# Cross attention front: x in four transfers, four context blocks scaled ahead of the token copies, token codes through uint8

### What does this kernel compute?

```python
def fake_quant(x, scale, zp):
    q = jnp.clip(jnp.round(x / scale + zp), 0, 255)
    return (q - zp) * scale
# x (16, 32, 512), ctx_4096 (16, 512, 512), fp32; scales 8/255, zero points 128
x = x + jnp.matmul(fake_quant(_layernorm(x), x1_scale, x1_zp),
                   fake_quant(ctx_4096, x2_scale, x2_zp))
...   # then L0 attention (4 bit weights), L0 ffn (sign weights), L1 cross attention, L1 attention, L1 ffn
```

### What was edited?

The four scalars, the two rope tables and the causal mask are requested by ScalarE and not by SyncE, and x comes in four transfers with a semaphore each. ScalarE scales context blocks 0 to 3 before it copies the transposed token tiles. The ring `cq` has four buffers, and VectorE waits for a free one before the clip and not between clip and rounding. A token tile is scaled straight into uint8, which rounds and clips in the conversion, and 128 is subtracted on the way back to fp32: two passes and the row sum where there were three and the row sum. The context blocks are clipped and rounded as before.

```diff
+NCQ = 4
+FIRST = 4
...
-        cq = [view(CC * D, F16).rearrange("p (c d) -> p c d", c=CC) for _ in range(2)]
+        cq = [view(CC * D, F16).rearrange("p (c d) -> p c d", c=CC) for _ in range(NCQ)]
+        xu = view(TT * D, U8).rearrange("p (t d) -> p t d", t=TT)
...
         @block.sync
         def _(sp):
-            for i, n in enumerate(["x1_scale", "x2_scale", "x1_zp", "x2_zp"]):
-                sp.dma_start(sc[:, i:i + 1], A["L0_xattn_" + n].rearrange("(a o) -> a o", a=1).partition_broadcast(P)).then_inc(s["scal_loaded"], 16)
-            sp.dma_start(x[:], A["x"].rearrange("b s d -> (b s) d").rearrange("(t p) d -> p t d", p=P)).then_inc(s["x_loaded"], 16)
-            sp.dma_start(cosT[:], A["rope_cos"]).then_inc(s["const_loaded"], 16)
-            sp.dma_start(sinT[:], A["rope_sin"]).then_inc(s["const_loaded"], 16)
-            sp.dma_start(causal[:], A["causal"]).then_inc(s["const_loaded"], 16)
+            for t in range(TT):
+                sp.dma_start(x[:, t, :], A["x"].rearrange("b s d -> (b s) d")[t * P:(t + 1) * P]).then_inc(x_loaded[t], 16)
...
         def norm_stats(ve, p, t):
             n = norm_at(p, t)
-            ve.wait_ge(s["x_ready"], n - TT) if p else ve.wait_ge(s["x_loaded"], 16)
+            ve.wait_ge(s["x_ready"], n - TT) if p else ve.wait_ge(x_loaded[t], 16)
...
             for t in range(TT):
-                ve.tensor_scalar(xn[:, t, :], xn[:, t, :], rc[:, 0:1], sc[:, 2:3], ALU.mult, ALU.add).then_inc(s["xq_step"], 1)
-                ve.wait_ge(s["xq_step"], 4 * t + 1)
-                ve.tensor_scalar(xn[:, t, :], xn[:, t, :], 255.0, 0.0, ALU.min, ALU.max).then_inc(s["xq_step"], 1)
-                ve.wait_ge(s["xq_step"], 4 * t + 2)
-                ve.tensor_scalar(xn[:, t, :], xn[:, t, :], ROUND, ROUND + MID, ALU.add, ALU.subtract).then_inc(s["xq_step"], 1)
-                ve.wait_ge(s["xq_step"], 4 * t + 3)
+                ve.tensor_scalar(xu[:, t, :], xn[:, t, :], rc[:, 0:1], sc[:, 2:3], ALU.mult, ALU.add).then_inc(s["xq_step"], 1)
+                ve.wait_ge(s["xq_step"], 3 * t + 1)
+                ve.tensor_scalar(xn[:, t, :], xu[:, t, :], MID, 1.0, ALU.subtract, ALU.mult).then_inc(s["xq_step"], 1)
+                ve.wait_ge(s["xq_step"], 3 * t + 2)
                 ve.reduce_sum(rowsum[:, t:t + 1], xn[:, t, :], AX_X).then_inc(s["xq_step"], 1)
...
             for b in range(B):
                 ve.wait_ge(s["ctx_scaled"], b + 1)
+                if b >= NCQ:
+                    ve.wait_ge(s["ctx_used"], b - NCQ + 1)
                 ve.tensor_scalar(cf[b % NC], cf[b % NC], 255.0, 0.0, ALU.min, ALU.max).then_inc(s["ctx_clipped"], 1)
                 ve.wait_ge(s["ctx_clipped"], b + 1)
-                if b >= 2:
-                    ve.wait_ge(s["ctx_used"], b - 1)
-                ve.tensor_scalar(cq[b % 2], cf[b % NC], ROUND, ROUND + MID, ALU.add, ALU.subtract).then_inc(s["ctx_coded"], 1)
+                ve.tensor_scalar(cq[b % NCQ], cf[b % NC], ROUND, ROUND + MID, ALU.add, ALU.subtract).then_inc(s["ctx_coded"], 1)
...
         @block.scalar
         def _(act):
+            for i, n in enumerate(["x1_scale", "x2_scale", "x1_zp", "x2_zp"]):
+                act.dma_start(sc[:, i:i + 1], A["L0_xattn_" + n].rearrange("(a o) -> a o", a=1).partition_broadcast(P)).then_inc(s["scal_loaded"], 16)
             act.preload_act_table_set("natural_log_exp_and_others")
-            split_high(act, 0)
+            act.dma_start(cosT[:], A["rope_cos"]).then_inc(s["const_loaded"], 16)
+            act.dma_start(sinT[:], A["rope_sin"]).then_inc(s["const_loaded"], 16)
+            act.dma_start(causal[:], A["causal"]).then_inc(s["const_loaded"], 16)
...
                 nc.scalar.activation(cf[b % NC], cf[b % NC], ACT.Identity, bias=sc[:, 3:4], scale=rc[:, 1:2]).then_inc(s["ctx_scaled"], 1)
+                if b == FIRST - 1:
+                    split_high(act, 0)
```

More of the change, by code:

```diff
@@ L14 @@
 I32 = mybir.dt.int32
+U8 = mybir.dt.uint8
 P = 128
@@ L102, in view @@
         def view(size, dt=F32):
-            words = size if dt in (F32, I32) else size // 2
+            words = size if dt in (F32, I32) else size // 4 if dt == U8 else size // 2
             v = area[:, taken[0]:taken[0] + words]
@@ L106, in view @@
             return v if dt == F32 else v.bitcast(dt)
-        names = """x_loaded scal_loaded const_loaded ident_zero ident_ready const_ready
+        names = """scal_loaded const_loaded ident_zero ident_ready const_ready
             scal_done ln_stats ln_aggr ln_var ln_rstd ln_out xq_step transposed xt_high xt_low x_ready
@@ L130, in build @@
         c_loaded = sem("c_loaded")
+        x_loaded = [sem(f"x_loaded{i}") for i in range(TT)]
         ow_loaded = [sem(f"ow_loaded{i}") for i in range(4)]
@@ L587, in _ @@
             pe.wait_ge(s["ident_ready"], 1)
-            transposes(pe, 0, "xq_step", 0, 4)
+            transposes(pe, 0, "xq_step", 0, 3)
             pe.wait_ge(s["xt_high"], TT)
@@ L596, in _ @@
                 for c in range(CC):
-                    nc.tensor.matmul(pa[S * i:S * i + S, :], xTh[:, c, b * S:(b + 1) * S], cq[b % 2][:, c, :], start=(c == 0), stop=(c == CC - 1))
-                    mm = nc.tensor.matmul(pb[S * i:S * i + S, :], ones16[:, 0:S], cq[b % 2][:, c, :], start=(c == 0), stop=(c == CC - 1))
+                    nc.tensor.matmul(pa[S * i:S * i + S, :], xTh[:, c, b * S:(b + 1) * S], cq[b % NCQ][:, c, :], start=(c == 0), stop=(c == CC - 1))
+                    mm = nc.tensor.matmul(pb[S * i:S * i + S, :], ones16[:, 0:S], cq[b % NCQ][:, c, :], start=(c == 0), stop=(c == CC - 1))
                 mm.then_inc(s["ctx_used"], 1)
@@ L1096, in _ @@
             for t in range(TT):
-                ve.tensor_scalar(xn[:, t, :], xn[:, t, :], rc[:, 0:1], sc[:, 2:3], ALU.mult, ALU.add).then_inc(s["xq_step"], 1)
-                ve.wait_ge(s["xq_step"], 4 * t + 1)
-                ve.tensor_scalar(xn[:, t, :], xn[:, t, :], 255.0, 0.0, ALU.min, ALU.max).then_inc(s["xq_step"], 1)
-                ve.wait_ge(s["xq_step"], 4 * t + 2)
-                ve.tensor_scalar(xn[:, t, :], xn[:, t, :], ROUND, ROUND + MID, ALU.add, ALU.subtract).then_inc(s["xq_step"], 1)
-                ve.wait_ge(s["xq_step"], 4 * t + 3)
+                ve.tensor_scalar(xu[:, t, :], xn[:, t, :], rc[:, 0:1], sc[:, 2:3], ALU.mult, ALU.add).then_inc(s["xq_step"], 1)
+                ve.wait_ge(s["xq_step"], 3 * t + 1)
+                ve.tensor_scalar(xn[:, t, :], xu[:, t, :], MID, 1.0, ALU.subtract, ALU.mult).then_inc(s["xq_step"], 1)
+                ve.wait_ge(s["xq_step"], 3 * t + 2)
                 ve.reduce_sum(rowsum[:, t:t + 1], xn[:, t, :], AX_X).then_inc(s["xq_step"], 1)
-            ve.wait_ge(s["xq_step"], 4 * TT)
+            ve.wait_ge(s["xq_step"], 3 * TT)
             ve.wait_ge(s["scal_done"], 5)
```

### What does the profiler show before the change?

The page is one execution under the profiler, slowest core; times in us unless marked ns, Lnnn a source line. Parts: engine busy times, 40 slices in busy tenths (PEclk is TensorE's granted clock), DMA queues, the critical chain, the costliest instruction groups (busy, mean ns, idle before and its releaser), DMA issues.

```text
span 1680.9 us, 28868 instructions
## 1 busy us (share of the span) xinstructions
PE 1521.2 (90%) x11432; PEld 758.5 (45%) x11432; DVE 1144.0 (68%) x2029; ACT 952.0 (57%) x1716; POOL 525.1 (31%) x392
## 2 busy tenths in 40 slices
PE   3577877898898999999999999999999999988699
PEld 1235454344333454444545454454545444445344
DVE  6989999667586566667766677677666667545323
ACT  3657777333688656557565666656575665522311
POOL 0258677000397323223222332223232322001000
PEclk9888988898899999999999999999999999988799
DMA  5834443482322333334333433334333336401032
GB/s 205 299 111 125 126 118 96 144 271 96 88 76 83 88 89 73 86 95 98 91 82 89 95 89 90 75 88 109 90 73 88 70 89 162 137 2 39 7 101 88
DMA packets 210320, 173.21 MB, mean 103 GB/s; under 512 B 145208, under 2 KB 153817, under 8 KB 208009
## 3 DMA queue, kind: packets, MB, share of 16 engines
q1 hardware_dynamic: 210184, 171.37, 37.3%
HBM read 128.03 MB, written 9.73 MB: 82 GB/s over the span
## 4 chain that ended last, share of the span: by engine, by line
PE 73%; DVE 14%; issue 4%; POOL 3%; ACT 3%; DMA 3%; SPq 0%; POOLq 0%; ACTq 0%; DVEq 0%
PE bank L581 22%; PE bank L582 21%; PE bank L583 21%; PE bank L825 5%; DVE area L1115 2%; DMA area<-in_ctx 2%; DVE area L1164 1%; DVE Ql L1200 1%; PE bank L810 1%; POOL area L2054 1%; DVE area L1157 1%; DVE area L1154 1%; POOL area L2074 1%; DVE stats L1047 1%; ACT area L1654 0%
## 5 line engine op out<-in xcount | busy, mean ns | idle before, releaser
L581 PE MATMUL bank<-area 128*128 128x512 f16 (+3 forms) x1792 | 492.2, 308 | 7.2 <-DVE area L1192 2.8
L582 PE MATMUL bank<-area 128*128 128x512 f16 (+3 forms) x1792 | 494.5, 308 | 0.0
L583 PE MATMUL bank<-area 128*128 128x512 f16 (+3 forms) x1792 | 492.8, 308 | 0.0
L2103 POOL TENSOR_TENSOR area<-area 128x512 f16<-128x512 f32 x128 | 148.9, 1163 | 299.8 <-ACT area L1845 299.8
L581 PEld LDWEIGHTS bank<-area 128*128 128x128 f16 (+1 forms) x1792 | 164.3, 97 | 153.1 <-issue 15.9
L583 PEld LDWEIGHTS bank<-area 128*128 128x128 f16 (+1 forms) x1792 | 164.3, 98 | 121.5 <-issue 1.1
L582 PEld LDWEIGHTS bank<-area 128*128 128x128 f16 (+1 forms) x1792 | 164.4, 98 | 114.7 <-issue 0.8
L1850 ACT ACTIVATE area<-bank 128x512 f16<-128x512 f32 x128 | 76.6, 598 | 220.9 <-PE bank L583 218.7
L1384 DVE SCALAR_TENSOR_TENSOR area<-bank,area 128x512 f16<-128x512 f32 x128 | 88.5, 692 | 165.8 <-ACT area L1846 165.7
L1387 DVE SCALAR_TENSOR_TENSOR area<-bank,area 128x512 f16<-128x512 f32 x128 | 88.2, 689 | 92.5 <-ACT area L1850 92.5
L1844 ACT ACTIVATE area<-bank 128x512 f16<-128x512 f32 x128 | 79.9, 624 | 96.6 <-PE bank L583 96.6
(11 more groups left out here) (232 smaller groups left out, 2993.5 us busy)
## 6 DMA issues: line engine op xcount, KB each, us to landing
area<-in_ctx SPq DMA_DIRECT2D x16, 1024.0 KB, 9.0
xn<-in_ctxT SPq DMA_DIRECT2D x16, 1024.0 KB, 4.8
area<-in_g_q SPq DMA_DIRECT2D x33, 256.0 KB, 3.0
g_pairs<-area SPq DMA_DIRECT2D x33, 256.0 KB, 2.0
Qh<-g_pairs SPq DMA_DIRECT2D x33, 256.0 KB, 2.7
area<-in_qw_q SPq DMA_DIRECT2D x32, 256.0 KB, 2.9
area<-in_scales_q SPq DMA_DIRECT2D x32, 256.0 KB, 3.5
area<-in_qw_o SPq DMA_DIRECT2D x32, 256.0 KB, 4.0
```

What stands on the lines that cost most here:

```text
L581: nc.tensor.matmul(ps, lh, rh, start=first, stop=False)
L582: nc.tensor.matmul(ps, lh, rl, start=False, stop=False)
L583: return nc.tensor.matmul(ps, ll, rh, start=False, stop=last)
L2103: pool.tensor_tensor(ksql[:, j, :], ksq[j % 2], ksqh[:, j, :], ALU.subtract).then_inc(s["q_sql"], 1)
```

### How fast was the old version?

| what | value |
|---|---|
| time, median of 3 | 1683.04 us (1681.63 to 1683.13) |
| profiled execution, its time / its span | 1682.72 / 1680.9 us |
| busy over the span: PE, DVE, ACT, POOL | 1521.2, 1144.0, 952.0, 525.1 us |
| scalars there, first VectorE operation on them | 7.30 us |
| x there, first statistics | 10.23 us |
| first context block begins to be scaled | 26.39 us |
| first context block coded | 31.07 us |
| last context block scaled | 77.07 to 79.17 us |
| last context block coded | 83.41 us |

### What did the forecast say?

Transfers and VectorE were taken to bound the stage, so only its start moves: 8 us plus 12.9 of token work plus 2.6 codes block 0 at 23.5, 7.6 us earlier, giving 1675.5 us, range 1672.5 to 1680.

### Did it help?

New time over old: 0.9965, so close to no change.

The kernel after the change takes 1676.29 us (median of 8 runs, 1673.78 to 1681.08) against 1682.89 us (8 runs, 1681.12 to 1685.13): ratio 0.9965, 95% interval 0.9952 to 0.9979, that is 5.9 us less (3.5 to 8.1). The ratio is taken over all executions and not from the two medians, which lie 6.6 us apart. The profiled execution is the slowest of the eight, 1681.08 us with a span of 1679.3; its trace shows well what the change did at the start, and less well what it is worth at the end.

A forecast was written before the change was run, and what follows sets the result against it.

The forecast's parts named there:

- What bounds the stage: From about 31 to 77 us transfers are full and VectorE over 90% busy; the change takes nothing there, only the beginning moves.
- ScalarE's order: Before block 0: ScalarE scales the first four blocks during VectorE's token work, so VectorE codes block 0 right after it.
- The token work: On VectorE before block 0: 14.8 us loses about 1.9 us, one pass and short handover per tile, leaving 12.9 us.
- The start of the token work: On VectorE at the kernel's head: starts at 8 us instead of 10.2, after the scalars, with x asked for 1.9 us sooner.
- Block 0 coded: End of the opening: token work ends at 20.9 us, 2.6 us more gives 23.5 instead of 31.09, 7.6 us earlier.
- The four-deep ring: fp16 code buffers between VectorE and TensorE: only keep a slow TensorE start from holding VectorE up; no size given.
- All that hangs on it shifts by the same: From block 0 onward: transfers and VectorE keep their old pace, so the whole stage and its dependents shift by 7.6 us.
- The slower case: At the start: scalars land near 21 us, block 0 coded at about 36.5, kernel takes 1688 us; slower given 0.03.

### Why was the prediction right, and where it was off?

The main cause: the kernel became 5.9 us faster (ratio 0.9965, 0.9952 to 0.9979) because the first context block (block 0) is coded 7.3 us sooner (23.75 us in place of 31.07), and with it the transfer of the fifth block and all that hangs on it. With VectorE held up before that block by 16 passes whose results nothing uses, everything else as in the changed kernel, the block was coded 8.2 us later and the ratio rose by 0.0049, 8.2 us: the gain was gone. The predicted 1675.5 us stands beside a measured 1676.29. That they lie within 1 us is partly luck, as single executions ran from 1673.78 to 1681.08 us and the two measurements of the same kernel gave 5.9 and 7.4 us of gain.

- **What bounds the stage.** The prediction said that from 31 to 77 us transfers and VectorE are both full, that the change takes nothing there, and that only the beginning of the stage moves. So it was: 7 us earlier, the same stretches show VectorE busy 21.48 of 24 and 14.00 of 15 us (21.54 and 13.96 before) and a DMA share of 1.05 and 0.98 (1.04 and 1.02). Two readings were a little loose: 21.54 of 24 us is 89.8% and not over 90%, and the rows cover 36 to 75 us, while from 31 to 36 us the DMA share was still 0.67.
- **ScalarE's order.** It was to take the scaling off the way to block 0. It did: with the order alone changed VectorE no longer waited 3.56 us for ScalarE, block 0 was coded 3.5 us sooner, and the kernel took 0.9974 of the time (4.4 us less, 2.5 to 6.2). With only the order put back in the changed kernel, 3.56 us of wait returned, block 0 was coded at 27.94 us, and the kernel took 0.9981 (3.2 us less, 1.7 to 4.5).
- **The token work.** Predicted 12.9 us after one pass less in each of four tiles, measured 12.93 (14.8 before). Writing uint8 costs what writing fp32 did, 0.55 us. With the three passes back it took 14.8 us again, and block 0 was coded at 25.43 us; the time rose by 1.5 us (ratio 0.9965 against 0.9956), too little beside the intervals to be shown by the times alone.
- **The start of the token work.** Predicted at 8 us, measured at 8.30, since the first operation on the scalars came at 7.83 and not at 7.30 us. Over the six traces with the changed start it came at 7.67 to 8.63 us, over the two with the old start at 7.30 and 7.38. This is now the first wait of the chain. The Trainium skill, DMA: Bandwidth & Descriptors, section "Issuing engines are not separate DMA queues", says that transfers begun by different engines run on the same 16 DMA engines and interleave; the traces fit this: asked for at the same times as before, but now beside x, the scalars came 0.3 to 1.3 us later. That x is what delays them is not shown by a run of its own. What the move gained is that x was asked for 1.9 us sooner and no longer ends a wait; the token work starts 1.9 us sooner by the trace, and no kernel tests this part alone.
- **Block 0 coded.** Predicted 23.5 us, in the trace 23.8. The sum of 7.6 us was 7.3.
- **The four-deep ring.** Said to help only against TensorE's slow start. With two buffers and nothing else changed VectorE waited 1.23 us for TensorE once, made it up by not waiting for the fifth block, and the kernel took 0.9958 of the time, no more than with four.
- **All that hangs on it shifts by the same.** This is the step that holds only in the mean. Over seven traces the first product of L0 attention moved by what block 0 moved to within 0.5 us, but for one of them: the profiled execution of the changed kernel, where it moved 4.9 us and not 7.3. There GpSimd's subtraction started 0.25 us before the clip of the last block and slowed it (2.18 us in place of 1.22), while before the change the clip had started first; and the last block's eight matmuls ran at the lower clock after 2.15 us without work (every 0.43 us in place of 0.22, 1.6 us in sum). In a second trace of the same kernel neither was there and 6.8 us arrived. Later, in code that no kernel here edits, the gain still wandered: it shrank by 1.7 us between the first product and a weight load at 373 us in that second trace, and by 2.0 us after 1414 us in the first. What makes these differences was not settled. Of the first eight executions of the changed kernel the four below 1676 us had a mean granted clock of 0.954 to 0.956 and the four above 0.950 to 0.952, but two later ones at 1677.3 and 1677.8 had 0.954, so the mean clock goes with the time only loosely.

The slower case, scalars so late that they hold VectorE until 21 us, did not come: the latest first statistics were at 9.09 us.

### What carries over to other kernels?

A stage in which transfers and an engine are both full can still be made to end sooner: look for what opens it. Here a ring of buffers stood full and idle until its first block was consumed, and that block waited 3.56 us only because one engine's program order put other work in front of it. Moving four copies there was worth about as much (3.5 us) as the earlier start and the saved passes together (3.8 us). Prove such a shift with a delay at the same place, and follow it through fixed points of the program, since one execution can lose a third of it on the way (2.4 of 7.3 us here).

### What did the runs show of the hardware?

- VectorE passes over 128x2048 fp32 take 1.23 us alone and 2.06 to 2.18 us when they meet GpSimd's subtraction of a 128x512 tile (1.16 us alone). Which passes are hit went by who started first: where GpSimd started 0.25 and 0.37 us before the clip (two traces), the clip took 2.18 us; where it started with the clip or after it (six traces), the clip took 1.22 us, and the pass behind the rounding 1.64 in place of 0.68.
- TensorE's clock did not follow from the idle time before a block alone. Each of the eight traces has two pauses of 4.32 us without work. Behind twelve of them the matmuls came every 0.43 us (its lower level, 1.2 GHz), behind four at first every 0.22 us (the upper level, 2.4 GHz), for 0.2 to 0.9 us, and then every 0.43. Behind the second pause it was the upper level in the kernel before and in the two kernels with ScalarE's order alone changed or put back, and the lower in the other five traces. Before the last block, 0.69 to 1.58 us of idle left it at the upper level in seven traces, and 2.15 us in the eighth did not.
- Four transfers of 4 bytes to each of 128 partitions, asked for by 2.11 us, were all there only between 7.3 and 8.6 us. The last of them took 5.2 to 6.5 us at the head of the kernel, not much less than 1 MB did there (x, asked for at 2.59 us, was there at 10.2, after 7.6 us).
- Converting fp32 to uint8 on the way out of a VectorE pass (128x512) took 0.54 to 0.55 us, and reading uint8 0.43 us, the same as fp32 in and out.
